# Low halves of the expert weights on VectorE in place of GpSimd, with the front lists reordered

## The chip, the cores and the metric

The kernel runs on one core of one Trainium2 chip. The metric is the time of the whole program on the device, in microseconds (us). A core has five engines that run their own lists of instructions in order and wait for each other by semaphores: TensorE (PE, matmuls; PEld is its weight load), VectorE (DVE), ScalarE (ACT), GpSimd (POOL) and SyncE (SP, which here issues transfers only).

## The reference

One layer: local attention, then a mixture of experts, on 4 x 1024 tokens of width 128.

```python
xp = layernorm(x) @ Wp.T + bp
q, k, v = heads of (xp @ Wq.T + bq) * scale, xp @ Wk.T + bk, xp @ Wv.T + bv     # 16 heads of 8
attn = softmax over the tokens s-1, s, s+1 (cyclic) of q . k
x = x + (sum of attn * v) @ Wo.T + bo
u = layernorm(x)
sel_w, sel_idx = top_k(softmax(u @ router_w.T + router_b), 2);  sel_w /= sel_w.sum()
ffn(u, w1, b1, w2, b2) = gelu(u @ w1.T + b1) @ w2.T + b2         # 128 -> 512 -> 128
x = x + ffn(u, shared) + sum over the 2 chosen of 8 experts of sel_w * ffn(u, expert)
```

## The kernel before

**Stages.** The front works through the four batches of 1024 tokens, overlapped: statistics and `norm1_half` (layernorm), `project` on TensorE with `evacuate` on ScalarE (8 uses per batch: transposed input, q, k, v in halves), `products` (q times the three neighbours' k, VectorE), `score`, `softmax_shift`, `exp_scores`, `softmax`, `probs_high` / `probs_low`, `spread_probs` (TensorE, 8 groups), `weigh` (VectorE, 8 groups), `out_project`, `residual`, `stats2`, `scale2`, `norm2_half`, `transpose2` / `transposed2`, `router`, `choose` (top 2), `rank` and `place` (the row where each token goes). Then GpSimd's `scatter(c)` writes the 2 x 1024 rows of batch c to `rows_by_expert` in DRAM with 16 indirect transfers. The shared expert runs on tiles of 512 tokens (`shared_up`, `shared_gelu`, `shared_split`, `shared_down`, `shared_out`, `shared_back`, `shared_add`), five of eight tiles in the front. Then a loop over 23 expert tiles of 512 rows (`slot_pe`, `slot_act`, `slot_dve`, `put_tile`, `load_tile`), then the last three shared tiles, then `token_sums` (8 groups of 512 tokens, two additions each, and a store to the output).

**Two halves of a number.** Every fp32 matmul of the feed-forward part is made of three fp32r matmuls: a high half, rounded by ScalarE, and a low half, value minus high half. The weights are split in the kernel: 18 pieces of 128x512, two of the shared expert and 16 of the experts. SyncE loads piece n into one of six raw buffers (`load_piece`, which waits until the low half of piece n - 6 is made, `raw_lo`), ScalarE makes the high half (`high_parts`, lines 663 to 673, signal `raw_hi`), GpSimd the low half (`low_part`, lines 499 to 502), and SyncE writes both halves to DRAM (`keep_parts`). `shared_gelu(0)` waits for all 18 (`raw_lo`), since the raw buffers are its own.

**Order.** Each engine's list is written out by hand as calls: GpSimd's at lines 562 to 601, ScalarE's from 742, VectorE's from 1099, TensorE's from 1426. An engine that waits holds up everything behind it in its list.

**Waits that the steps of the change meet.** `rows_ready(c)` on GpSimd waits for `norm2_half(c)`, `place(c)` (signal `routed`) and `gate(c)` (ScalarE, line 659); `scatter(c)` stands behind it. The row buffers are two: `norm2_half(c)`, `choose(c)` and `gate(c)` for c of 2 and 3 wait until all 16 transfers of `scatter(c - 2)` have landed. `add_bo(b)` (line 495) is a transfer on GpSimd's queue that adds the output bias to batch b, and `residual(b)` waits for it. `scale1` and `scale2(0)` make reciprocal roots by a power on GpSimd; `scale2(1)` to `(3)` are made on VectorE (line 948 on). SyncE waits for scatters 0 to 2, loads the rows of expert tiles 0 and 1 (line 433), stores four pads (line 449; 512 rows of 524 bytes each), loads the rows of tile 2 (after the gate values of tile 0, the first step of `slot_dve(-1)` on VectorE, which is the last entry of the front's list), stores four more pads, and goes on with `load_tile(0)`: weights of tile 2 and rows of tile 3. At `load_tile(2)` it waits for scatter(3). `token_sums(g)` waits for `y_in[g]`, the return of the experts' outputs (SyncE, line 476).

## Time and profile before

| | us |
|---|---|
| median of 3 runs | 378.43 |
| lowest, highest | 377.56, 380.01 |
| profiled execution, its own time | 379.1 |
| its span, first to last instruction | 377.4 |

| engine | busy us | share | instructions |
|---|---|---|---|
| TensorE | 316.2 | 84% | 1528 |
| VectorE | 283.7 | 75% | 764 |
| GpSimd | 209.4 | 56% | 217 |
| ScalarE | 201.1 | 53% | 364 |

The profile page cuts the span into 40 slices of 9.4 us. VectorE is busy 7 to 10 tenths in every slice from 47 to 170 us, TensorE 9 or more in every slice from 198 to 321 us, which is most of the loop over the expert tiles. In the front no engine is alone at its limit, so the shares don't say what a change there is worth: that is read from the chain of waits, which goes back from the last instruction to what released each step, and from the timelines of the engines. A timeline row gives the start, the length and the operation, with the number of instructions in it, and in brackets the idle time before it and what ended it.

### The profile page before, as it was taken

The page shows a single profiled execution, that of the slowest core. Times are in us where ns is not written, and L with a number is a line of the kernel's source. Part 1 is how long each engine was busy: PE and PEld are TensorE (multiplying, and loading weights), DVE is VectorE, ACT ScalarE, POOL GpSimd, SP SyncE. Part 2 cuts the span into 40 slices and gives each one's busy share as a digit, 9 for nine tenths or more (in the row PEclk, how much of TensorE's full clock was granted, in tenths as well). Part 3 has the DMA queues.
Part 4 walks back from the last instruction along what each step waited for, and adds up shares of the span by engine and source line. Part 5 has one row for each costly group of instructions (what it writes and reads, how often), then busy time and mean ns, then how long its engine had stood idle before and what let it go on. Part 6 is the DMA issues. An engine that isn't in the chain of part 4 may idle for free.

```text
span 377.4 us, 6150 instructions
## 1 busy us (share of the span) xinstructions
PE 316.2 (84%) x1528; PEld 243.5 (65%) x1528; DVE 283.7 (75%) x764; ACT 201.1 (53%) x364; POOL 209.4 (56%) x217
## 2 busy tenths in 40 slices
PE   2588995995995998978849999999999999779940
PEld 2334764862593976755638888888888888556730
DVE  2765779799799899996735787878787887744666
ACT  1374473742324225676334777767686868535620
POOL 7535056178854757778601666665656666667100
PEclk9999998899898798999869999999999999988995
DMA  6916069526432111639985878778787877300586
GB/s 160 303 49 167 3 184 338 202 72 230 91 141 99 59 43 45 217 85 207 162 276 144 267 237 254 240 227 249 230 242 216 262 230 211 124 1 2 179 304 187
DMA packets 50793, 65.46 MB, mean 173 GB/s; under 512 B 5692, under 2 KB 38975, under 8 KB 50768
## 3 DMA queue, kind: packets, MB, share of 16 engines
q1 hardware_dynamic: 44480, 54.21, 48.4%
q0 software_dynamic: 5568, 10.61, 10.0%
q10 hardware_dynamic: 720, 0.36, 0.5%
q8 instruction: 9, 0.15, 0.2%
q14 instruction: 16, 0.13, 0.1%
HBM read 43.76 MB, written 23.22 MB: 177 GB/s over the span
## 4 chain that ended last, share of the span: by engine, by line
PE 46%; DVE 11%; issue 4%; DMA 3%; ACT 2%; SPq 2%; DVEq 0%; ACTq 0%
PE bank L1538 5%; PE bank L1540 5%; PE bank L1539 5%; PE bank L1555 5%; PE bank L1553 5%; PE bank L1554 5%; DMA xs<-rows_by_expert 3%; PE bank L1521 3%; PE bank L1515 2%; DVE h_lo L1022 2%; DVE x_all L1277 1%; PE bank L1400 1%; PE bank L1402 1%; PE bank L1401 1%; PE bank L1416 1%
## 5 line engine op out<-in xcount | busy, mean ns | idle before, releaser
L615 POOL DMA_INDIRECT expert_outputs<-y_sb,y_row x92 | 95.7, 1040 | 68.7 <-DVE y_row L1247 47.6
L831 ACT ACTIVATE h_sb<-bank,b_tile 128x512 f32<-128x512 f32 x92 | 61.7, 700 | 49.6 <-PE bank L1555 47.1
L526 POOL DMA_INDIRECT rows_by_expert<-rows,pos x64 | 69.1, 1080 | 29.7 <-issue 17.7
L1263 DVE TENSOR_TENSOR h_lo<-h_sb,h_hi 128x512 fp32r<-128x512 f32 x92 | 63.3, 690 | 22.1 <-ACT h_hi L833 18.9
L1538 PE MATMUL bank<-work 128*128 128x512 f32 x92 | 40.3, 439 | 0.0
L1553 PE MATMUL bank<-h_hi,work 128*128 128x512 f32 x92 | 38.5, 419 | 0.0
L1539 PE MATMUL bank<-work 128*128 128x512 f32 x92 | 38.1, 414 | 0.0
L1540 PE MATMUL bank<-work 128*128 128x512 f32 x92 | 38.0, 413 | 0.0
L1555 PE MATMUL bank<-h_hi,work 128*128 128x512 f32 x92 | 37.0, 402 | 0.0
L1554 PE MATMUL bank<-h_lo,work 128*128 128x512 f32 x92 | 36.6, 398 | 0.0
L833 ACT ACTIVATE h_hi<-bank,b_tile 128x512 fp32r<-128x512 f32 x46 | 31.9, 694 | 0.0
L1316 PE MATMUL bank<-arena,wcomb 128*128 128x512 f32 x48 | 27.2, 688 | 2.3 <-ACT arena L723 2.3
L1261 DVE CAST h_hi<-h_sb 128x512 fp32r<-128x512 f32 x46 | 19.8, 430 | 11.3 <-PE bank L1555 9.6
L694 ACT ACTIVATE h_sb<-bank,sb_sb 128x512 f32<-128x512 f32 x32 | 21.7, 697 | 10.7 <-PE bank L1402 9.2
L1327 PE MATMUL bank<-arena,score_mask 128*128 128x384 f32 x64 | 23.4, 514 | 3.3 <-DVE soft L893 2.2
L697 ACT ACTIVATE h_hi<-bank,sb_sb 128x512 fp32r<-128x512 f32 x26 | 18.1, 695 | 13.8 <-PE bank L1418 13.8
L725 ACT ACTIVATE arena<-bank,bcomb 128x512 f32<-128x512 f32 x24 | 16.3, 684 | 14.4 <-PE bank L1316 14.1
L1347 PE MATMUL bank<-attn_sb,arena 128*128 128x128 f32 x192 | 23.4, 279 | 0.0
L1347 PEld LDWEIGHTS bank<-attn_sb,arena 128*128 128x128 f32 x192 | 22.9, 195 | 0.6 <-issue 0.5
L1022 DVE TENSOR_TENSOR h_lo<-h_sb,h_hi 128x512 fp32r<-128x512 f32 x32 | 21.2, 687 | 0.7 <-ACT h_hi L697 0.2
L1540 PEld LDWEIGHTS bank<-work 128*128 128x128 f32 x92 | 18.6, 202 | 4.5
L1244 DVE SCALAR_TENSOR_TENSOR y_sb<-y_gate,bank 128x512 f32<-128x512 f32 x23 | 15.7, 681 | 7.1 <-PE bank L1521 5.6
(182 smaller groups left out, 701.4 us busy)
## 6 DMA issues: line engine op xcount, KB each, us to landing
work<-expert_weights SPq DMA_DIRECT2D x46, 512.0 KB, 3.9
expert_weights<-work SPq DMA_DIRECT2D x16, 512.0 KB, 4.1
xs<-rows_by_expert SPq DMA_DIRECT2D x23, 262.0 KB
arena<-expert_outputs SPq DMA_DIRECT2D x6, 512.0 KB, 6.3
h_sb<-ew_t SPq DMA_DIRECT2D x10, 256.0 KB, 4.3
rows_by_expert<-pad_rows SPq DMA_DIRECT2D x9, 262.0 KB, 6.4
x_all<-x SPq DMA_DIRECT2D x4, 512.0 KB, 5.3
x_all<-bo POOLq DMA_DIRECT2D x4, 512.0 KB, 6.6
```

Source lines behind the costliest of these rows:

```text
L526: g.indirect_dma_start(xg[:, :], bass.IndirectOffsetOnAxis(ap=pos[:, c * TB + t:c * TB + t + 1], axis=0), rows[c % 2][:, t, :], None).then ...
L615: g.indirect_dma_start(yg[:, :], bass.IndirectOffsetOnAxis(ap=y_row[par][:, j:j + 1], axis=0), y_sb[par][:, j, :], None, bounds_check=last ...
L831: last = a.activation(h_sb[:, c, :], bank[UP[c]][:, :], ACT.Gelu_apprx_tanh, bias=bias)
L833: last = a.activation(h_hi[:, c, :], bank[UP[c]][:, :], ACT.Gelu_apprx_tanh, bias=bias)
L1263: v.tensor_tensor(h_lo[:, c, :], h_sb[:, c, :], h_hi[:, c, :].bitcast(fp32), ALU.subtract).then_inc(ph.h_lo, 1)
L1347: last = m.matmul(bank[5 + half][:, t * D:(t + 1) * D], weighted[half][:, n, t * P:(t + 1) * P], wo_sb, start=(n == 0), stop=(n == NEIGH - 1))
L1538: m.matmul(to, w_hi, hi, start=True, stop=False)
L1539: m.matmul(to, w_hi, lo, start=False, stop=False)
L1540: m.matmul(to, w_lo, hi, start=False, stop=True).then_inc(ph.up, 1)
L1553: m.matmul(bank[DOWN][:, :], w_hi, h_hi[:, c, :], start=(c == 0), stop=False)
L1554: m.matmul(bank[DOWN][:, :], w_hi, h_lo[:, c, :], start=False, stop=False)
L1555: m.matmul(bank[DOWN][:, :], w_lo, h_hi[:, c, :], start=False, stop=(c == FC - 1))\
```

## The change

The 18 low halves of the weights are made by VectorE and no longer by GpSimd, by the same subtraction. The lists of GpSimd, ScalarE, VectorE and TensorE ahead of the expert loop are written in a new order. Near the end the sums of token groups 0 and 1, not of group 0 alone, stand ahead of the last `shared_add`. Nothing else differs; SyncE's code is as before.

```diff
--- before.py
+++ after.py
@@ -496,11 +496,6 @@
                             bo.rearrange("(a n) -> a n", a=1).to_broadcast([P, TB * D]),
                             accum_op=ALU.add).then_inc(bo_added[b], 16)
 
-            def low_part(n):
-                _, hi, lo = raw_piece(n)
-                pool.wait_ge(raw_hi, n + 1)
-                g.tensor_tensor(lo, raw[n % RAWS], hi.bitcast(fp32), ALU.subtract).then_inc(raw_lo, 1)
-
             def scale1(b):
 
                 cols = slice(b * TB, (b + 1) * TB)
@@ -559,39 +554,22 @@
             g.memset(used[:, :], 0.0)
             g.memset(ends[:, :, :], 0.0).then_inc(const_ready, 1)
 
-            pieces = iter(range(WEIGHT_PIECES))
-
-            def low_parts(n):
-                for _ in range(n):
-                    low_part(next(pieces))
-
             scale1(0)
             add_bo(0)
             scale1(1)
-            low_parts(1)
             link(g.memset(pad_rows[:, :, :], 0.0))
+            add_bo(1)
             scale1(2)
-            add_bo(1)
-            low_parts(2)
             scale1(3)
-            low_parts(1)
             link(g.memset(pad_rows[:, :, D:D + 1], float(PAD_TOKEN)))
-            low_parts(1)
+            scale2(0)
             add_bo(2)
             g.memset(pad_rows[:, :, D + 1:D + 2], -1.0).then_inc(pad_ready, 1)
-            low_parts(1)
-            scale2(0)
-            low_parts(5)
             number_rows(0)
             rows_ready(0)
-            scatter(0, range(0, 1))
-            low_parts(4)
-            scatter(0, range(1, 5))
+            scatter(0, range(0, 4))
             add_bo(3)
-            scatter(0, range(5, 7))
-            low_parts(2)
-            scatter(0, range(7, 8))
-            low_parts(1)
+            scatter(0, range(4, 8))
             number_rows(1)
             rows_ready(1)
             scatter(1, range(0, 8))
@@ -739,71 +717,78 @@
                 act.wait_ge(shifted, c + 1)
                 a.activation(soft[:, :, :], soft[:, :, :], ACT.Exp).then_inc(exps, 1)
 
-            evacuate(0, range(0, 2))
-            high_parts(2)
-            evacuate(0, range(2, 7))
+            evacuate(0, range(0, 3))
+            high_parts(1)
+            evacuate(0, range(3, 7))
             high_parts(1)
             norm1_half(1, 0)
             evacuate(0, range(7, 8))
+            high_parts(1)
             norm1_half(1, 1)
-            evacuate(1, range(0, 1))
+            evacuate(1, range(0, 2))
             exp_scores(0)
-            evacuate(1, range(1, 3))
+            evacuate(1, range(2, 4))
             probs_high(0)
-            evacuate(1, range(3, 7))
+            evacuate(1, range(4, 5))
+            high_parts(1)
+            evacuate(1, range(5, 6))
             norm1_half(2, 0)
             norm1_half(2, 1)
+            evacuate(1, range(6, 8))
             high_parts(2)
-            evacuate(1, range(7, 8))
+            exp_scores(1)
+            evacuate(2, range(0, 1))
             high_parts(1)
-            exp_scores(1)
-            evacuate(2, range(0, 2))
+            evacuate(2, range(1, 2))
             probs_high(1)
-            high_parts(1)
             evacuate(2, range(2, 4))
+            norm1_half(3, 0)
             high_parts(1)
             evacuate(2, range(4, 5))
-            high_parts(2)
-            evacuate(2, range(5, 7))
-            transposed2(0, (0, 1,))
+            high_parts(1)
+            transposed2(0, (0,))
+            evacuate(2, range(5, 6))
+            transposed2(0, (1,))
+            evacuate(2, range(6, 7))
+            high_parts(1)
             evacuate(2, range(7, 8))
-            high_parts(1)
-            norm1_half(3, 0)
             norm1_half(3, 1)
             high_parts(1)
-            evacuate(3, range(0, 1))
-            gate(0)
-            evacuate(3, range(1, 2))
+            evacuate(3, range(0, 2))
             high_parts(1)
             evacuate(3, range(2, 4))
+            high_parts(1)
+            evacuate(3, range(4, 6))
             high_parts(2)
-            evacuate(3, range(4, 6))
             transposed2(1, (0,))
             exp_scores(2)
-            transposed2(1, (1,))
-            evacuate(3, range(6, 7))
             probs_high(2)
             high_parts(1)
             exp_scores(3)
+            gate(0)
+            evacuate(3, range(6, 7))
+            high_parts(1)
+            transposed2(1, (1,))
+            high_parts(1)
+            load_function(ACT.Gelu_apprx_tanh)
             evacuate(3, range(7, 8))
-            high_parts(1)
             probs_high(3)
-            load_function(ACT.Gelu_apprx_tanh)
+            act.wait_ge(bias_in, 16 * 3)
+            shared_gelu(0, (0,))
             gate(1)
-            high_parts(1)
-            act.wait_ge(bias_in, 16 * 3)
-            shared_gelu(0, (0, 1, 2,))
+            shared_gelu(0, (1, 2,))
             transposed2(2, (0, 1,))
             shared_gelu(0, (3,))
-            shared_gelu(1, (0, 1,))
+            shared_gelu(1, (0,))
             gate(2)
-            shared_gelu(1, (2,))
+            shared_gelu(1, (1, 2,))
+            transposed2(3, (0,))
             shared_out(0)
-            transposed2(3, (0, 1,))
+            transposed2(3, (1,))
             shared_gelu(1, (3,))
             shared_gelu(2, (0, 1, 2, 3,))
+            gate(3)
             shared_out(1)
-            gate(3)
             shared_gelu(3, (0, 1, 2, 3,))
             shared_out(2)
             shared_gelu(4, (0, 1, 2,))
@@ -973,6 +958,16 @@
                 v.tensor_tensor(xt_lo[:, cols], bank[5 + j][:, :], xt_hi[:, cols].bitcast(fp32), ALU.subtract)\
                     .then_inc(xt_lo_done, 1)
 
+            pieces = iter(range(WEIGHT_PIECES))
+
+            def low_parts(many):
+
+                for _ in range(many):
+                    n = next(pieces)
+                    _, hi, lo = raw_piece(n)
+                    dve.wait_ge(raw_hi, n + 1)
+                    v.tensor_tensor(lo, raw[n % RAWS], hi.bitcast(fp32), ALU.subtract).then_inc(raw_lo, 1)
+
             over = lambda m: m[:, :].unsqueeze(2).to_broadcast([P, TB, EXPERTS])
             by_expert = lambda m: m[:, :].unsqueeze(1).to_broadcast([P, TB, EXPERTS])
 
@@ -1110,81 +1105,103 @@
             stats1_batch(2)
             shift1(1)
             stats1_batch(3)
+            low_parts(1)
             dve.wait_ge(const_ready, 1)
             products(0, 0)
+            low_parts(1)
             products(0, 1)
             softmax_shift(0)
             softmax(0)
             probs_low(0)
-            weigh(0, 0, 1, 2, 3)
+            low_parts(1)
+            shift1(2)
+            weigh(0, 0, 1, 2)
+            shift1(3)
+            weigh(0, 3, 4, 5)
             products(1, 0)
             products(1, 1)
+            weigh(0, 6)
             residual(0, 0)
-            weigh(0, 4)
-            shift1(2)
-            weigh(0, 5)
+            low_parts(1)
             stats2(0, 0)
-            shift1(3)
-            weigh(0, 6, 7)
+            low_parts(1)
+            weigh(0, 7)
             softmax_shift(1)
+            low_parts(1)
             softmax(1)
             residual(0, 1)
             probs_low(1)
             stats2(0, 1)
+            low_parts(1)
             weigh(1, 0, 1, 2)
             norm2_half(0, 0)
+            norm2_half(0, 1)
             weigh(1, 3)
-            norm2_half(0, 1)
+            low_parts(1)
+            transposed2(0, 0)
             weigh(1, 4)
-            transposed2(0, 0)
-            weigh(1, 5)
             transposed2(0, 1)
             products(2, 0)
+            weigh(1, 5)
+            low_parts(1)
             weigh(1, 6)
             choose(0)
             weigh(1, 7)
             residual(1, 0)
             place(0)
+            stats2(1, 0)
             products(2, 1)
+            low_parts(1)
             residual(1, 1)
-            stats2(1, 0)
+            low_parts(1)
             stats2(1, 1)
+            low_parts(1)
             scale2(1)
             norm2_half(1, 0)
-            norm2_half(1, 1)
             products(3, 0)
             softmax_shift(2)
+            low_parts(1)
             products(3, 1)
             softmax(2)
+            norm2_half(1, 1)
+            probs_low(2)
+            low_parts(1)
+            softmax_shift(3)
+            weigh(2, 0)
             transposed2(1, 0)
-            probs_low(2)
-            softmax_shift(3)
-            weigh(2, 0, 1, 2, 3, 4)
+            weigh(2, 1, 2)
+            low_parts(1)
+            weigh(2, 3)
             transposed2(1, 1)
-            weigh(2, 5, 6)
+            low_parts(1)
             softmax(3)
+            weigh(2, 4, 5)
             residual(2, 0)
+            low_parts(1)
+            stats2(2, 0)
+            weigh(2, 6)
+            low_parts(1)
             weigh(2, 7)
             probs_low(3)
-            stats2(2, 0)
             choose(1)
             residual(2, 1)
-            weigh(3, 0)
+            weigh(3, 0, 1)
             stats2(2, 1)
             place(1)
+            weigh(3, 2)
             scale2(2)
+            weigh(3, 3)
             norm2_half(2, 0)
-            weigh(3, 1, 2)
+            shared_split(0, 0)
             norm2_half(2, 1)
-            weigh(3, 3)
             transposed2(2, 0)
-            weigh(3, 4, 5)
-            shared_split(0, 0, 1, 2)
+            shared_split(0, 1, 2)
+            weigh(3, 4)
             transposed2(2, 1)
+            weigh(3, 5)
             shared_split(0, 3)
-            weigh(3, 6)
             residual(3, 0)
-            weigh(3, 7)
+            weigh(3, 6, 7)
             stats2(3, 0)
             choose(2)
             residual(3, 1)
@@ -1195,25 +1212,23 @@
             norm2_half(3, 1)
             shared_split(1, 0, 1)
             transposed2(3, 0)
+            shared_split(1, 2)
             transposed2(3, 1)
             early_tables()
             shared_add(0)
-            shared_split(1, 2, 3)
+            shared_split(1, 3)
             choose(3)
             shared_split(2, 0)
             place(3)
-            shared_split(2, 1, 2)
             expert_ends()
-            shared_split(2, 3)
             slot_biases(0, EARLY)
-            shared_split(3, 0)
+            shared_split(2, 1, 2, 3)
             shared_add(1)
-            shared_split(3, 1, 2)
             late_tables()
-            shared_add(2)
-            shared_split(3, 3)
+            shared_split(3, 0, 1, 2, 3)
             shared_split(4, 0)
             slot_biases(EARLY, SLOT_TILES - EARLY)
+            shared_add(2)
             shared_split(4, 1, 2, 3)
 
             def slot_dve(dve, i, par, half):
@@ -1282,9 +1297,9 @@
             for i in range(SH_BEFORE + 1, SH_TILES):
                 shared_split(i)
                 shared_add(i - 1)
-            token_sums(0)
+            token_sums(0, 1)
             shared_add(SH_TILES - 1)
-            token_sums(*range(1, Y_GROUPS))
+            token_sums(*range(2, Y_GROUPS))
 
 
         @block.tensor
@@ -1426,15 +1441,15 @@
-            project(1, range(0, 5))
+            project(1, range(0, 6))
             spread_probs(0, 0, 1)
-            project(1, range(5, 6))
+            project(1, range(6, 7))
             spread_probs(0, 2, 3)
-            project(1, range(6, 8))
+            project(1, range(7, 8))
+            spread_probs(0, 4, 5)
             out_project(0, 0)
-            spread_probs(0, 4, 5)
+            spread_probs(0, 6, 7)
             score(1, 0)
-            spread_probs(0, 6, 7)
...
@@ -1460,44 +1476,45 @@
             score(2, 0)
             project(3, range(4, 6))
             score(2, 1)
+            transpose2(1, 0)
             project(3, range(6, 7))
-            transpose2(1, 0, 1)
             score(3, 0)
             score(3, 1)
-            spread_probs(2, 0, 1)
             project(3, range(7, 8))
-            spread_probs(2, 2, 3, 4, 5, 6)
+            spread_probs(2, 0, 1, 2)
+            transpose2(1, 1)
+            spread_probs(2, 3, 4)
             out_project(2, 0)
-            spread_probs(2, 7)
...
-            shared_up(0, 3)
-            spread_probs(3, 3, 4)
-            transpose2(2, 1)
-            spread_probs(3, 5)
+            shared_up(0, 1)
+            spread_probs(3, 3)
+            shared_up(0, 2, 3)
+            spread_probs(3, 4, 5)
+            transpose2(2, 0, 1)
             out_project(3, 0)
             spread_probs(3, 6, 7)
             router(2)
             out_project(3, 1)
-            shared_up(1, 0)
             rank(2)
-            shared_up(1, 1, 2, 3)
+            shared_up(1, 0, 1, 2, 3)
...
```

## Rows read from the trace of the kernel before

**Rows 1.** The chain of waits in order of time: start, length, what; from 174 us.
```profile
174.28 0.40 SPq L432
...
182.49 11.27 DMA xs<-rows_by_expert
```

**Rows 2.** Timeline of GpSimd (start, length, operation): two trains of low parts.
```profile
58.16 4.93 POOL L502 TENSOR_TENSOR work<-h_sb,work 128x512 fp32r<-128x512 f32 x4
...
82.35 3.71 POOL L502 TENSOR_TENSOR work<-h_sb,work 128x512 fp32r<-128x512 f32 x3
```

**Rows 3.** Timeline of VectorE at the ends of the steps named.
```profile
56.01 1.79 DVE L923 TENSOR_TENSOR arena<-bank,arena 128x384 f32<-128x384 f32 x3
58.22 4.95 DVE L965 TENSOR_SCALAR rows<-x_all,mv,rstd 128x128 f32<-128x128 f32 x4 [0.42 <-POOL rstd L515]
...
63.56 1.10 DVE L965 TENSOR_SCALAR rows<-x_all,mv,rstd 128x128 f32<-128x128 f32 x4
...
77.03 1.76 DVE L912 TENSOR_TENSOR arena<-arena 128x1536 f32<-128x1536 f32 x1
...
81.65 4.45 DVE L948 TENSOR_SCALAR neg_half<-mv 128x8 f32<-128x8 f32 x1
...
93.27 1.75 DVE L912 TENSOR_TENSOR arena<-arena 128x1536 f32<-128x1536 f32 x1
...
117.47 0.21 DVE L1011 TENSOR_REDUCE pos<-sel 128x8 int32<-128x64 f32 x1
...
120.28 1.12 DVE L965 TENSOR_SCALAR rows<-x_all,mv,rstd 128x128 f32<-128x128 f32 x4
...
127.14 1.89 DVE L1022 TENSOR_TENSOR h_lo<-h_sb,h_hi 128x512 fp32r<-128x512 f32 x3
...
142.00 2.14 DVE L965 TENSOR_SCALAR rows<-x_all,mv,rstd 128x128 f32<-128x128 f32 x8
...
173.63 0.22 DVE L1226 SCALAR_TENSOR_TENSOR y_rows<-xs,slot_expert 128x4 int32<-128x4 f32 x1
```

**Rows 4.** All instructions of lines 948 and 965: durations in ns, min/median/max.
```profile
L948 DVE TENSOR_SCALAR neg_half<-mv x3: 172/172/4447, 81.7 to 139.5; 128x8 f32<-128x8 f32 x3
...
L965 DVE TENSOR_SCALAR rows<-x_all,mv,rstd x32: 331/342/1302, 58.2 to 143.8; 128x128 f32<-128x128 f32 x32
```

**Rows 5.** Waits of VectorE, 21 to 174 us: total us, times, longest.
```profile
DVE top L892 <- PE bank L1327: 7.8, 3, 3.9
...
DVE lg L982 <- PE bank L1370: 1.2, 1, 1.2
```

**Rows 6.** Timeline of GpSimd: scatters, and the transfer of `add_bo(3)`.
```profile
93.43 2.42 POOL L526 DMA_INDIRECT rows_by_expert<-rows,pos  x1 [0.30 <-issue]
...
98.37 1.02 POOL L495 DMA_DIRECT2D x_all<-bo  x1
...
137.82 0.96 POOL L526 DMA_INDIRECT rows_by_expert<-rows,pos  x1 [0.31 <-issue]
...
142.44 1.01 POOL L526 DMA_INDIRECT rows_by_expert<-rows,pos  x1 [3.44 <-ACT rows L659]
...
145.02 1.16 POOL L526 DMA_INDIRECT rows_by_expert<-rows,pos  x1 [0.30 <-issue]
...
162.51 1.50 POOL L526 DMA_INDIRECT rows_by_expert<-rows,pos  x1 [0.30 <-issue]
```

**Rows 7.** Timeline of ScalarE: the exponential of batch 3.
```profile
101.63 0.52 ACT L740 ACTIVATE soft<-soft 128x384 f32<-128x384 f32 x1 [3.46 <-DVE soft L893]
```

**Rows 8.** Timeline of SyncE's issues: rows of tiles 0 and 1; experts' outputs.
```profile
166.12 1.95 SPq L433 DMA_DIRECT2D xs<-rows_by_expert  x2
...
352.33 4.54 SPq L476 DMA_DIRECT2D arena<-expert_outputs  x6
```

**Rows 9.** Timeline of VectorE at the end: last `shared_add` and last sum.
```profile
364.65 0.69 DVE L1028 TENSOR_TENSOR x_all<-bank,x_all 128x512 f32<-128x512 f32 x1 [2.15 <-PE bank L1423]
...
373.95 0.69 DVE L1279 TENSOR_TENSOR x_all<-rows,x_all 128x512 f32<-128x512 f32 x1
```

More of the change, by code:

```diff
@@ L1446, in _ @@
             spread_probs(1, 3)
+            transpose2(0, 0)
+            spread_probs(1, 4)
+            transpose2(0, 1)
             project(2, range(6, 7))
-            transpose2(0, 0)
-            spread_probs(1, 4, 5)
-            transpose2(0, 1)
+            spread_probs(1, 5)
+            project(2, range(7, 8))
+            router(0)
             spread_probs(1, 6)
-            project(2, range(7, 8))
+            out_project(1, 0)
             spread_probs(1, 7)
-            router(0)
-            out_project(1, 0)
             project(3, range(0, 2))
@@ L1462, in _ @@
             score(2, 1)
+            transpose2(1, 0)
             project(3, range(6, 7))
-            transpose2(1, 0, 1)
             score(3, 0)
             score(3, 1)
-            spread_probs(2, 0, 1)
             project(3, range(7, 8))
-            spread_probs(2, 2, 3, 4, 5, 6)
+            spread_probs(2, 0, 1, 2)
+            transpose2(1, 1)
+            spread_probs(2, 3, 4)
             out_project(2, 0)
-            spread_probs(2, 7)
+            spread_probs(2, 5, 6, 7)
             router(1)
-            spread_probs(3, 0)
+            shared_up(0, 0)
             out_project(2, 1)
-            spread_probs(3, 1)
+            spread_probs(3, 0, 1)
             rank(1)
-            shared_up(0, 0, 1)
             spread_probs(3, 2)
-            shared_up(0, 2)
-            transpose2(2, 0)
-            shared_up(0, 3)
-            spread_probs(3, 3, 4)
-            transpose2(2, 1)
-            spread_probs(3, 5)
+            shared_up(0, 1)
[3 more added lines that the diff above has]
+            transpose2(2, 0, 1)
             out_project(3, 0)
@@ L1488, in _ @@
             out_project(3, 1)
-            shared_up(1, 0)
             rank(2)
-            shared_up(1, 1, 2, 3)
+            shared_up(1, 0, 1, 2, 3)
             shared_down(0, 0, 1, 2, 3)
-            transpose2(3, 0, 1)
-            shared_up(2, 0, 1, 2, 3)
+            transpose2(3, 0)
+            shared_up(2, 0)
+            transpose2(3, 1)
+            shared_up(2, 1, 2)
+            router(3)
+            shared_up(2, 3)
             shared_back(0)
-            router(3)
             shared_down(1, 0, 1, 2, 3)
-            shared_up(3, 0, 1)
+            shared_up(3, 0)
             rank(3)
-            shared_up(3, 2, 3)
+            shared_up(3, 1, 2, 3)
             shared_back(1)
```

## The prediction

> **What bounds the kernel now.** I read the chain of waits first. Its last part is a loop in which TensorE hardly waits, and the change leaves that loop alone. The end is therefore set by when the loop gets going, and by the tail. Going back from the loop's first long stretch at 193.8, the chain is: TensorE waited for the rows of expert tile 3, whose transfer took 11.3 us; SyncE issued it at 182.5, behind four pad stores; SyncE had stood until 174.3 for the gate values of VectorE's `slot_dve(-1)` [rows 1]. The timeline of VectorE shows that step at 173.6, at the very end of the hand-written list [rows 3]. From 57 us on this list has few holes; the largest group of its waits from 21 to 174 us is 7.8 us before three `softmax_shift`s, 5.7 of it before 50 us [rows 3, 5]. The front is bound by VectorE's list, and beside it by GpSimd's 64 scatters, which VectorE waits for in turn (`norm2_half(c)` and `choose(c)` for c of 2 and 3 wait until `scatter(c - 2)` has landed).
>
> The second thing to see is a stall that no wait explains. VectorE's four operations of `norm2_half(0, 0)` take 4.95 us, where the four of the second half take 1.10, and one of 8 columns in `scale2(1)` takes 4.45 in place of 0.17. Both end as a train of four `low_part`s on GpSimd ends, 58.16 to 63.09 and 81.12 to 86.06 [rows 2, 3, 4]. VectorE stands still for 3.85 + 4.28 = 8.1 us.
>
> **The change part by part.**
>
> *The low parts.* GpSimd loses 18 operations of about 1.3 us. VectorE gains 18 subtractions of 128x512, and it already does the same subtraction in line 1022: three in 1.89, so 0.6 us each and 10.8 in all [rows 3]. GpSimd then has no tensor work beside `norm2_half` and `scale2(1)`, so the 8.1 us stall goes. The net price is 2.7 us of VectorE time before any hole is filled. Bounds: 8.1 saved to 0 saved (if the stall were not caused by these operations).
>
> The Trainium skill, page "SBUF — State Buffer", section "Who interferes with whom", says that VectorE's two-port operations and any GpSimd operation lock each other out for a whole instruction. The trace agrees: VectorE advanced by about one operation per `low_part`, its slowest 1.30 us [rows 4].
>
> *VectorE's list, by differences against before.* Up to the third `weigh(1, ...)` seven low parts come in. Before, that stretch ended at 57.8 [rows 3]. The low parts stand in holes: before the first `products`, under the scores of batch 0 (3.9 us of waiting), behind `probs_low(0)`, under the exponentials. `shift1(2)` now comes early, which lets ScalarE go on. Against that ScalarE evacuates one use more ahead of `probs_high(0)`, and TensorE projects one more ahead of the first spread. I take 4.2 us of added work as fully hidden; bare of cover it would cost 4.2. So 57.8 stays.
>
> From there to the end of `place(0)` it was 77.0 - 57.8 = 19.2 us. Take off the stall (3.85) and, by choice, 1.9 of short waits behind it, since TensorE no longer has to catch up (the wait for the router was 1.2 of them [rows 5]); add two low parts (1.2). That gives 14.65; I take 14.5, so `place(0)` ends at 72.3.
>
> From there to the end of `softmax_shift(3)`, which ScalarE's exponential follows at once, it was 101.6 - 77.0 = 24.6 [rows 3, 7]. Take off the stall (4.28), 2.1 of the 7.8 us for scores and `transposed2(1, 0)`, which moves behind it (0.6); add five low parts (3.0). That gives 20.6, so 92.9, nine us earlier than before.
>
> To the end of `place(1)` it was 117.7 - 101.6 = 16.1. Add four low parts (2.4), the moved `transposed2` (0.6) and `weigh(3, 1)` (0.5), less 0.5 of waits: 19.1, so 112.0, six earlier.
>
> *The gate of batch 0 and the scatters.* Here six us are not all kept. ScalarE's `gate(0)` moves from between the evacuations of batch 3 to behind `exp_scores(3)`, and `rows_ready(0)` on GpSimd waits for it. Scatter(0) started right behind `place(0)`; now it starts after the softmax shift (92.9), the exponential (0.5) and the gate (0.2): about 93.5 [rows 7]. Queued behind that wait on GpSimd are all 64 scatters and `add_bo(3)`. A scatter takes 0.96 + 0.31 = 1.27 us, so 16 take 20.3; `add_bo(3)` adds 1.3. The four low parts that now run beside it on VectorE cost something. Bounds per low part: 0, and the whole 0.68 of the operation, since a scatter that began beside a 1.75 us VectorE multiplication of two SBUF operands took 2.42 in place of 0.96, until that multiplication was over. The nearest row is a scatter beside the same subtraction in line 1022: 1.16, so 0.2 each [rows 3, 6]. Sum 22.4, so the last scatter of batch 0 is issued at 115.9. Landing took 166.1 - 164.0 = 2.1 [rows 6, 8]: 118.0.
>
> The same page of the Trainium skill, same section, reports a probe in which `tensor_tensor` did not stall descriptor generation; by that the four would cost nothing and the sum below would be 0.8 us better. The 2.42 us row speaks against it.
>
> VectorE reaches `norm2_half(2, 0)` at 112.0 + 3.5 (two weighings, `scale2(2)`) = 115.5 and waits 2.5 us. Late behind it are TensorE's `transpose2(2)` and the shared splits. Before it started this step at 120.3, 2.8 us behind the end of `place(1)` [rows 3]. Scatter(1) follows without a hole: `place(1)` and `gate(1)` are ready. It runs 116.1 to 136.4 and has landed at 138.5. VectorE needed 142.0 - 120.3 = 21.7 from one step to the next; less three weighings that are moved ahead (1.5) and some 1.4 of waits for TensorE it would get there at 118.0 + 18.8 = 136.8, and waits 1.7. It starts at 138.5, against 142.0 [rows 3]: 3.5 gained.
>
> From there to `slot_dve(-1)` the work is the same in another order: 173.6 - 142.0 = 31.6. I add 0.5 for the earlier places of `shared_add(0)` and `rank(3)`, where TensorE may be just late. So 170.6, a gain of 3.0. Scatter(2) starts by `gate(2)`, now one shared chunk earlier on ScalarE, at about 136.8 against 142.4, and ends 5.6 earlier, so SyncE's row loads and first four pads go out in time. The 20.2 us from 173.6 to 193.8 (loads, pads, the crowded transfer) I take over unchanged. Bounds: if the queue is emptier because the first pads and scatter(3) are six us earlier, 5.3 more could be won, all of TensorE's wait for that transfer; if it is as crowded and the order of issue worse, nothing is won. Front: 3.0.
>
> *The tail.* `token_sums(1)` moves ahead of the last `shared_add`. VectorE waited 2.15 us there [rows 9], and the two additions take 1.32 (14 from 365.26 to 374.6). Group 1's rows were asked for at about 353 [rows 8], nine us before. So 1.3 us are taken off the end; at worst nothing, if those rows are late.
>
> **Sum.** 3.0 + 1.3 = 4.3 us. The profiled execution took 379.1 with a span of 377.4: now 374.8 with 373.1. The median of the runs shown is 0.7 lower, 378.4, which gives 374.1.
>
> **The rivals.**
>
> *The front gains nothing* (waits that I don't see take the 3.0 us: a low part now blocks VectorE when ScalarE's high part or the piece's load is late, and everything in its list stands behind it). For: 18 new places to wait, each fed by ScalarE and SyncE. Against: each piece's high part stands well ahead in ScalarE's list. Only the tail is left: 377.1.
>
> *More is won* because rows of tile 3 land sooner. Half of the 5.3: 371.5. For: scatter(3) and the pads end earlier. Against: the second four pads still wait for VectorE's gates.
>
> *Slower: the scatters become the bound.* Everything behind 93.5 hangs on `gate(0)`. Each us by which `exp_scores(3)` is later goes through 32 scatters to `norm2_half(3, 0)` one for one. The front's gain is gone at 96.5, the whole at 97.8; at the old time of `exp_scores(3)` (101.6, gate 102.2) the result is 374.1 + 8.7 = 382.8 [rows 7]. For: `gate(0)` is wanted at 75 us and queued behind a step that was at 101.6. Against: from the forecast there are 4 us of room.
>
> *The move doesn't remove the stall*: 374.1 + 8.1 = 382.2. Against: the two ends coincide to 0.1 us, twice.
>
> **How the numbers follow.** Forecast 0.47 (own range 372.3 to 375.6), more won 0.13, nothing at the front 0.25, scatters bound 0.11, stall stays 0.04. About 1% (3.8 us) is what a measurement of this kernel can tell from no change; the forecast lies just beyond it. Faster by over 1% (below 374.6): 0.37 of the forecast's share and 0.13 of the next, 0.50. Slower (above 382.2): 0.10 of the last two. Within: 0.40. The range from 371.0 to 379.5 leaves out the last two cases and the lower end of the second.
>
> **What would show it.** `norm2_half` and `scale2(1)` without an operation over 1 us; `place(0)` ended near 72 and `place(1)` near 112; scatter(0) from about 93; VectorE waiting for scatters before `norm2_half(2)` and `(3)`; tile 3's transposes near 190.8; 12 additions, not 14, behind the last `shared_add`. I am wrong if `softmax_shift(3)` ends after 96, or if low parts on VectorE wait for ScalarE by more than 2 us in all.

## The result, and the profile after

The changed kernel takes 372.84 us (median of 4 runs, 371.92 to 373.47) where the kernel before takes 378.66 (4 runs on the same chip): ratio 0.984, interval 0.9805 to 0.9867. The forecast was 374.1. The profiled execution took 372.4 us with a span of 370.4: 7.0 us of span less, where the sum had 4.3.

The page of the kernel after: busy times, and the lines and engines of the chain that ended last.
```profile
span 370.4 us, 6153 instructions
...
PE 312.7 (84%) x1528; PEld 240.3 (65%) x1528; DVE 284.9 (77%) x782; ACT 200.4 (54%) x364; POOL 184.7 (50%) x199
...
PE 52%; DVE 19%; POOL 11%; issue 8%; DMA 3%; ACT 3%; SPq 2%; DVEq 0%; POOLq 0%; ACTq 0%
```
GpSimd has 11% of the chain, most of it (8%) by its scatters, for which VectorE waits. All durations of the two lines that stalled [rows 4], min/median/max in ns, two answers:
```profile
L933 DVE TENSOR_SCALAR neg_half<-mv x3: 160/166/171, 77.2 to 132.9; 128x8 f32<-128x8 f32 x3
...
L950 DVE TENSOR_SCALAR rows<-x_all,mv,rstd x32: 337/342/442, 56.9 to 138.6; 128x128 f32<-128x128 f32 x32
```
The longest was 4447 and 1302 ns, and is 171 and 442. VectorE's timeline at the ends of the steps [rows 3, 9]:
```profile
56.86 2.15 DVE L950 TENSOR_SCALAR rows<-x_all,mv,rstd 128x128 f32<-128x128 f32 x8
...
70.66 0.21 DVE L1006 TENSOR_REDUCE pos<-sel 128x8 int32<-128x64 f32 x1
...
90.47 0.56 DVE L878 TENSOR_TENSOR soft<-bank,top 128x384 f32<-128x384 f32 x1
...
109.97 0.21 DVE L1006 TENSOR_REDUCE pos<-sel 128x8 int32<-128x64 f32 x1
...
115.70 1.11 DVE L950 TENSOR_SCALAR rows<-x_all,mv,rstd 128x128 f32<-128x128 f32 x4 [1.98 <-DMA rows_by_expert<-rows,pos]
...
136.78 1.47 DVE L950 TENSOR_SCALAR rows<-x_all,mv,rstd 128x128 f32<-128x128 f32 x5 [1.36 <-DMA rows_by_expert<-rows,pos]
...
168.77 0.22 DVE L1241 SCALAR_TENSOR_TENSOR y_rows<-xs,slot_expert 128x4 int32<-128x4 f32 x1
...
359.00 0.69 DVE L1023 TENSOR_TENSOR x_all<-bank,x_all 128x512 f32<-128x512 f32 x1 [0.83 <-PE bank L1438]
...
366.96 0.69 DVE L1294 TENSOR_TENSOR x_all<-rows,x_all 128x512 f32<-128x512 f32 x1
```
GpSimd's timeline: the first and the last of the 16 scatters of batch 0 [rows 6].
```profile
92.62 1.12 POOL L521 DMA_INDIRECT rows_by_expert<-rows,pos  x1 [34.60 <-ACT rows L637]
...
113.35 0.97 POOL L521 DMA_INDIRECT rows_by_expert<-rows,pos  x1 [0.30 <-issue]
```
And the chain of waits from SyncE's issue of the rows of tile 3 [rows 1]:
```profile
177.92 10.19 DMA xs<-rows_by_expert
188.15 1.12 PE bank L1532 x4
```
From there to the last `shared_add` both kernels take 170.85 us (193.80 to 364.65, 188.15 to 359.00). So the loop gave nothing, and in these two profiles the front gave 5.65 and the tail 1.34. That the two agree to the last digit is chance: in the profiles below the same stretch takes 168.5 to 170.9 us. How VectorE won its time in the first half of the front is seen in one stretch, 21 to 93 us, before and after (length, busy time with instructions, clock, DMA share, GB/s; two answers):
```profile
21.00:93.00 72.00, 55.75 (x136) 0.95 0.49 159
```
```profile
21.00:93.00 72.00, 62.37 (x154) 1.00 0.46 146
```
Before, 8.1 of the 55.75 us were stall (the time by which operations ran longer than alone, beside GpSimd's), so 47.6 were its own work. After, 14 low parts, 0.60 apart and 0.68 long, are 8.4 to 9.5 of the 62.37, so 52.9 to 54.0. It is 5.2 us or more further in its list, although it carries the low parts: it lost the stall, and its idle time in the stretch fell from 16.2 to 9.6 us.

### The profile page after: what moved, and what is told of

It is laid out like the page before. It is cut to its first block, busy times and chain, and to the rows that moved or that the text cites. A ratio compares the mean times of both kernels' runs of the same rounds, so it can differ in the third digit from the quotient of the medians.

```text
span 370.4 us, 6153 instructions
## 1 busy us (share of the span) xinstructions
PE 312.7 (84%) x1528; PEld 240.3 (65%) x1528; DVE 284.9 (77%) x782; ACT 200.4 (54%) x364; POOL 184.7 (50%) x199
## 4 chain that ended last, share of the span: by engine, by line
PE 52%; DVE 19%; POOL 11%; issue 8%; DMA 3%; ACT 3%; SPq 2%; DVEq 0%; POOLq 0%; ACTq 0%
POOL rows_by_expert L521 8%; PE bank L1555 6%; PE bank L1556 6%; PE bank L1557 6%; PE bank L1572 5%; PE bank L1570 5%; PE bank L1571 5%; PE bank L1331 4%; PE bank L1538 3%; PE bank L1342 3%; DMA xs<-rows_by_expert 3%; PE bank L1532 3%; DVE h_lo L1017 2%; DVE arena L897 2%; DVE work L969 1%
## 5 line engine op out<-in xcount | busy, mean ns | idle before, releaser
L521 POOL DMA_INDIRECT rows_by_expert<-rows,pos x64 | 66.5, 1038 | 53.7 <-ACT rows L637 34.6
L672 ACT ACTIVATE h_sb<-bank,sb_sb 128x512 f32<-128x512 f32 x32 | 21.7, 697 | 17.5 <-PE bank L1417 15.6
L1276 DVE CAST h_hi<-h_sb 128x512 fp32r<-128x512 f32 x46 | 19.6, 426 | 11.8 <-PE bank L1572 10.2
L1331 PE MATMUL bank<-arena,wcomb 128*128 128x512 f32 x48 | 25.3, 644 | 1.6 <-ACT arena L701 1.6
L1362 PE MATMUL bank<-attn_sb,arena 128*128 128x128 f32 x192 | 25.4, 293 | 0.9 <-DVE arena L908 0.9
L1362 PEld LDWEIGHTS bank<-attn_sb,arena 128*128 128x128 f32 x192 | 24.4, 207 | 2.1 <-DVE arena L908 2.0
L1342 PE MATMUL bank<-arena,score_mask 128*128 128x384 f32 x64 | 21.7, 487 | 2.4 <-DVE soft L878 1.3
L703 ACT ACTIVATE arena<-bank,bcomb 128x512 f32<-128x512 f32 x24 | 16.2, 683 | 11.1 <-PE bank L1331 6.9
```

The source lines that it names most:

```text
L521: g.indirect_dma_start(xg[:, :], bass.IndirectOffsetOnAxis(ap=pos[:, c * TB + t:c * TB + t + 1], axis=0), rows[c % 2][:, t, :], None).then ...
L1331: last = m.matmul(to[:, :], wcomb[:, w * D:(w + 1) * D], xnt[:, (j % 2) * 512:(j % 2 + 1) * 512], start=True, stop=True)
L1362: last = m.matmul(bank[5 + half][:, t * D:(t + 1) * D], weighted[half][:, n, t * P:(t + 1) * P], wo_sb, start=(n == 0), stop=(n == NEIGH - 1))
```

## The experiments

The kernels ran in three sets: e1 to e4, e5 to e8, and the four with no number. Each ratio is to the kernel before on the same chip, which took 377.1 us in the first set, 378.9 in the second and 381.0 in the last. The table gives starts in us: of VectorE's `norm2_half(0, 0)`, the last reduction of `place(0)`, the reduction of `softmax_shift(3)`, GpSimd's first scatter, `norm2_half(2, 0)`, `norm2_half(3, 0)`, `slot_dve(-1)`, TensorE's transposes of tile 3 ("loop"), and the span.

| kernel | n2h(0) | place(0) | shift(3) | scatter | n2h(2) | n2h(3) | slot | loop | span |
|---|---|---|---|---|---|---|---|---|---|
| before | 58.2 | 76.7 | 100.5 | 77.9 | 120.3 | 142.0 | 173.6 | 193.8 | 377.4 |
| after | 56.9 | 70.7 | 89.9 | 92.6 | 115.7 | 136.8 | 168.8 | 188.2 | 370.4 |
| after_again | 57.1 | 70.9 | 90.1 | 92.9 | 116.3 | 137.2 | 169.3 | 189.4 | 369.3 |
| e4_trains_held | 57.2 | 72.0 | 91.6 | 73.3 | 115.6 | 137.6 | 169.3 | 189.1 | 372.2 |
| e3_lows_old_order | 58.4 | 72.6 | 92.8 | 73.8 | 115.3 | 136.5 | 168.2 | 188.5 | 371.5 |
| move_and_tail_old_order | 57.7 | 71.9 | 92.1 | 73.1 | 114.0 | 135.3 | 166.9 | 190.3 | 371.9 |
| e5_lows_back | 57.9 | 78.8 | 96.6 | 99.7 | 125.0 | 146.5 | 180.0 | 198.6 | 380.1 |
| e6_lows_back_held | 57.4 | 71.8 | 90.6 | 96.7 | 122.1 | 143.2 | 176.4 | 196.2 | 378.4 |
| e7_gate0_early | 57.5 | 71.3 | 90.7 | 72.5 | 114.8 | 135.6 | 169.1 | 187.7 | 369.3 |
| gate0_early_again | 56.7 | 70.5 | 89.9 | 71.8 | 113.5 | 134.1 | 167.7 | 189.2 | 370.7 |
| e8_gate0_late | 57.7 | 71.4 | 90.7 | 97.1 | 120.6 | 141.8 | 173.8 | 193.0 | 373.9 |
| lows_twice | 59.8 | 74.8 | 97.6 | 100.4 | 125.2 | 145.8 | 179.3 | 201.8 | 383.3 |

**The tail alone, taken out and put in.** Expected of the first:

> The changed kernel with the sums of token group 1 put back behind the last shared addition. If the tail's step is worth what its timeline says (two additions of 1.3 us in a hole), this is 1.3 us slower than the changed kernel: 374.1 us. If the store at the end hides it, the same: 372.8.

```diff
-            token_sums(0, 1)
+            token_sums(0)
...
-            token_sums(*range(2, Y_GROUPS))
+            token_sums(*range(1, Y_GROUPS))
```
Measured: 373.14 us, ratio 0.988 (0.985 to 0.9906). The expected times were for the chip of the first result; by the ratios this is 1.6 us slower than the change, with intervals that overlap. And the same edit backwards in the kernel before:

> The kernel before with the tail's step alone. Theory: 1.3 us off, 377.3 us, 0.9965 of before. Rival (the transfers at the end set the time): 378.6.

Measured: 376.67 us, ratio 0.9986 (0.9966 to 1.0005). VectorE's timeline at the last `shared_add` of the first and of the second:
```profile
357.03 0.69 DVE L1023 TENSOR_TENSOR x_all<-bank,x_all 128x512 f32<-128x512 f32 x1 [2.15 <-PE bank L1438]
```
```profile
364.28 0.69 DVE L1028 TENSOR_TENSOR x_all<-bank,x_all 128x512 f32<-128x512 f32 x1 [0.84 <-PE bank L1423]
```
The wait is 2.15 with one group ahead of it and 0.84 with two, as the two additions of 0.66 us apiece demand. To the end of the span it is 375.7 - 364.3 = 11.4 us where it was 377.4 - 364.65 = 12.75. So the step works in either kernel, at 1.3 us in a profile; timed alone it is 0.5 (interval to 1.3), which I can't tell from 1.3 or from nothing.

**The stall alone taken away.** All work stays where it was; GpSimd only holds two trains until VectorE's operations are over.

> The kernel before with two waits added on GpSimd: its train of five low parts starts only behind norm2_half(0), the one of four only behind norm2_half(1). All work stays where it was; only the overlap with VectorE's tensor_scalar operations goes. Theory of the stall: those run at 0.34 and 0.17 us again, the front is 4 to 7 us shorter, 372 to 375 us. Rival (VectorE waits for something else there, or the time is lost again behind it): 378 to 379 us.

```diff
             scale2(0)
+            pool.wait_ge(norm2, 2)
             low_parts(5)
...
             scatter(0, range(0, 1))
+            pool.wait_ge(norm2, 4)
             low_parts(4)
```
Measured: 373.66 us, ratio 0.9895 (0.9862 to 0.9927). The two stalled places, VectorE's timeline:
```profile
57.23 1.12 DVE L967 TENSOR_SCALAR rows<-x_all,mv,rstd 128x128 f32<-128x128 f32 x4 [0.41 <-POOL rstd L515]
...
78.16 0.17 DVE L950 TENSOR_SCALAR neg_half<-mv 128x8 f32<-128x8 f32 x1
```
4.95 and 4.45 us are 1.12 and 0.17. Two waits give 4 us of the change's 6, and of the 4.6 that the move alone gives below: for that much the low parts need not go to VectorE, they must only not run beside these operations. That the trains cause the stall is hereby shown. A part of it only moves, though. The held train now runs beside `choose(0)`, VectorE's timeline:
```profile
65.19 1.30 DVE L988 TENSOR_TENSOR cand<-lg,m 128x64 f32<-128x64 f32 x1
66.53 1.21 DVE L989 TENSOR_TENSOR cand<-cand,rank_weight 128x64 f32<-128x64 f32 x1
```
In the change these two take 0.22 and 0.23 us. Up to the end of `softmax_shift(3)` VectorE does the same operations as before in 4.8 us less of busy time, not in 8.1 less.

**The move without the new order.** GpSimd's 18 low parts go out, and VectorE gets 18 beside the same steps as in the change; the first two are shown.

> The kernel before with the 18 low parts on VectorE, put in beside the same steps as in the change, and otherwise the old order. Theory of the stall (8.1 us of VectorE are given back, 10.8 added, some 5 to 7 of them in holes): front 2 to 4 us shorter, 375 to 377 us. Rival (the new order makes the gain; VectorE's added work must be paid in the old one): 381 to 385 us.

```diff
-            low_parts(5)
...
             dve.wait_ge(const_ready, 1)
+            low_parts(1)
             products(0, 0)
+            low_parts(1)
```
Measured: 372.99 us, ratio 0.9877 (0.9844 to 0.991), 4.6 us less than before where I expected 2 to 4, and like e1_sums_as_before, which has the new order and the same tail. And with the tail's step as well:

> The order of the kernel before on every list, the 18 low parts on VectorE beside the same steps as in the change, and groups 0 and 1 ahead of the last shared_add. Theory (reordering adds nothing; moving the low parts and the tail step are the whole gain): the time of the changed kernel within 0.7 us, 371.8 to 373.2. Rival (the new order carries part of it): at least 1.5 us above the changed kernel, 374 to 376. Its profile then has the last shared_add to the end of the span in about 11.4 us, and the scatters of block 0 spread from about 74 to 99 us.

Measured: 374.79 us, ratio 0.9847 (0.9814 to 0.988), beside 374.15 and 0.9831 (0.9806 to 0.9856) for the changed kernel on that chip:

> The changed kernel as it is, on the chip on which the three kernels below run, so that they can be set against it directly. Expected from its first runs and their interval: 371.7 to 373.5 us, 0.981 to 0.987 of the kernel before.

By the medians the new order of all lists brings 0.6 us. That is less than these runs can tell; their intervals leave room for about 2. Its profile has a surprise: `slot_dve(-1)` is 2.4 us earlier than in after_again, and the loop 0.9 later. More on this below.

**The new order without the move.** VectorE's 18 low parts go out of the changed kernel, and GpSimd gets its own back, in other portions than before (16 ahead of the first scatter in place of 11). The largest portion is shown:

> The changed kernel with its new order, but the 18 low parts made by GpSimd again, as soon as their high parts are there (its two last behind the first scatters). Theory of the stall: VectorE is rid of 10.8 us of subtractions but meets GpSimd's low parts in norm2_half and scale2(1), one to one operation; with two to six of those meetings of 1.2 us the front is as with the change or up to 5 us shorter: 368 to 373 us. Rival (the new order is only good with the low parts on VectorE): 376 us or more.

```diff
             scale2(0)
             add_bo(2)
             g.memset(pad_rows[:, :, D + 1:D + 2], -1.0).then_inc(pad_ready, 1)
+            low_parts(10)
             number_rows(0)
```
Measured: 381.41 us, ratio 1.0046 (1.002 to 1.0071), 8 to 13 us above what I expected and where the rival had it (376 or more). The new order with GpSimd's old portions was not run, so how much of this is the portions stays open.

The same with the trains held back as in e4_trains_held:

> As the last, with GpSimd's low parts held: the second train waits for norm2_half(0), the third for norm2_half(1). No meeting with VectorE's tensor_scalar operations is left, and VectorE has 10.8 us less to do before gate(0). Theory (VectorE's list sets when gate(0) comes, and that sets the scatters): softmax_shift(3) 5 to 8 us earlier, near 85, end 4 to 7 us below the change, 366 to 369 us. Rival (TensorE and ScalarE set the front once VectorE is relieved, or the third train delays the scatters): within 1.5 us of the change.

```diff
+            pool.wait_ge(norm2, 2)
+            low_parts(5)
+            pool.wait_ge(norm2, 4)
+            low_parts(5)
```
Measured: 377.31 us, ratio 0.9962 (0.9931 to 0.9993), again 8 to 11 us above, and above the rival's range too (within 1.5 of the change). VectorE's timeline of the first, where `norm2_half(0)` should take 2.14:
```profile
57.85 6.51 DVE L967 TENSOR_SCALAR rows<-x_all,mv,rstd 128x128 f32<-128x128 f32 x8 [0.41 <-POOL rstd L515]
```
GpSimd's timeline of the second, trains behind which its scatters queue:
```profile
59.63 6.51 POOL L502 TENSOR_TENSOR work<-h_sb,work 128x512 fp32r<-128x512 f32 x4 [1.08 <-DVE rows L970]
...
91.28 4.99 POOL L502 TENSOR_TENSOR work<-h_sb,work 128x512 fp32r<-128x512 f32 x4
...
96.74 1.12 POOL L526 DMA_INDIRECT rows_by_expert<-rows,pos  x1 [0.30 <-POOL rows L520]
```

Without the low parts VectorE had to be faster, and was not: its step `softmax_shift(3)` stands at 90.6, in the change at 89.9. Two groups of its instructions from 21 to 93 us, in e6_lows_back_held and in the change (count, busy us, mean ns, idle before it):
```profile
L917 DVE TENSOR_TENSOR arena<-arena 128x1536 f32<-128x1536 f32 x8 | 15.0, 1901 | 3.1 <-ACT arena L734 3.1
...
L992 DVE TENSOR_TENSOR cand<-cand,rank_weight 128x64 f32<-128x64 f32 x2 | 1.4, 713 | 0.1
```
```profile
L897 DVE TENSOR_TENSOR arena<-arena 128x1536 f32<-128x1536 f32 x8 | 13.9, 1752 | 0.7 <-ACT arena L714 0.7
...
L982 DVE TENSOR_TENSOR cand<-cand,rank_weight 128x64 f32<-128x64 f32 x2 | 0.5, 228 | 0.1
```
And its busy time there:
```profile
21.00:93.00 72.00, 57.50 (x138) 0.98 0.41 125
```
It is busy for 57.5 us in place of 62.4, only 4.9 less for 14 low parts (8.4 to 9.5) less, so its other operations got slower by about four; set side by side, the 212 others up to the end of `softmax_shift(3)` take 3.4 us more than in the change. And its waits sum to 12.6 us in place of 8.0. The saving went about half into operations that run longer beside GpSimd's trains and half into waits, most of them for ScalarE and TensorE. Then the trains delay what GpSimd has next: scatter(0) starts at 96.7, though its gate's inputs were there at 92.4, as ScalarE's 0.20 us at 92.16 shows, and runs to 120.6. `place(1)` ends at 109.9, no later than in the change (110.2), and VectorE then waits for these scatters:
```profile
122.11 1.25 DVE L970 TENSOR_SCALAR rows<-x_all,mv,rstd 128x128 f32<-128x128 f32 x4 [8.67 <-DMA rows_by_expert<-rows,pos]
```
My error was to take VectorE's list as a sum of prices, and GpSimd's queue as free.

**The gate of batch 0.** Moved later on ScalarE, and moved earlier, behind `evacuate(3, range(0, 2))`:

> The changed kernel with gate(0) 3.6 us later, behind the table load. Theory (all scatters hang on gate(0), one for one): end 3 to 4 us above the change, 376 to 377 us, VectorE's two waits together some 4 us longer. Rival (there is room): the change's time within 1 us.

```diff
-            gate(0)
             evacuate(3, range(6, 7))
...
             load_function(ACT.Gelu_apprx_tanh)
+            gate(0)
             evacuate(3, range(7, 8))
```
Measured: 376.70 us, ratio 0.9939 (0.9915 to 0.9962). GpSimd's first scatter and VectorE's wait for the last of batch 0:
```profile
97.07 1.12 POOL L521 DMA_INDIRECT rows_by_expert<-rows,pos  x1 [38.26 <-ACT rows L637]
```
```profile
120.58 1.12 DVE L950 TENSOR_SCALAR rows<-x_all,mv,rstd 128x128 f32<-128x128 f32 x4 [5.35 <-DMA rows_by_expert<-rows,pos]
```
4.45 us later at the first scatter, 4.9 at `norm2_half(2, 0)`, 5.0 at `norm2_half(3, 0)` and `slot_dve(-1)`, 4.8 at the loop: one for one, as the rival of the scatters had it. Of the 4.45 this profile was 0.8 late already at `softmax_shift(3)`; by the timed ratios the whole is 3.9 us, as expected.

> The changed kernel with gate(0) on ScalarE ahead, behind the evacuation of batch 3's transposed input, so that scatter(0) starts right behind place(0). Theory (VectorE's waits for the scatters, 2.0 and 1.4 us in the changed kernel, go; its list alone is then the bound): 1 to 3 us below the change, 370 to 372 us. Rival (the scatters are hidden anyway): the same within 0.5 us.

Measured: 371.26 us, ratio 0.978 (0.972 to 0.9848). Once more, beside the changed kernel:

> The changed kernel with gate(0) right behind evacuate(3, range(0, 2)) on ScalarE once more, beside the changed kernel. If what it showed (371.26 us) is a gain over the change, it lies 1 to 2 us below the changed kernel here and its interval lies wholly below that kernel's time: 370.5 to 371.5. Rival: the place of gate(0), once it is not late, gives nothing beyond the change, because the list of VectorE and late products of TensorE set the pace instead: within 0.7 us of the changed kernel.

Measured: 372.48 us, ratio 0.9777 (0.9752 to 0.9803), 1.7 below after_again. The sign is the same in both, and the intervals of the last set lie just apart (0.9803 and 0.9806); the ranges of the single times overlap (371.91 to 373.70, 371.39 to 375.31). This is the fastest version tried, by an amount that the runs hardly separate. VectorE's waits from 93 to 172 us in e7_gate0_early:
```profile
DVE x_all L917 <- PE bank L1362: 2.9, 2, 2.3
...
DVE slot_at L1000 <- PE bank L1397: 1.7, 1, 1.7
```
With the scatters off the path, it waits for TensorE instead, so `slot_dve(-1)` gains nothing or 1.5 us (169.1 and 167.7; 168.8 and 169.3 in the change).

**More VectorE work at the same places.** Each of the 18 low parts is done twice.

> The changed kernel with each of the 18 low parts on VectorE computed twice, the second behind the first: 18 times 0.68 us or 12.3 us of further VectorE work ahead of the expert loop, at the very places where the change put such work. Theory (the low parts lie where VectorE would wait for the gate of block 0, for TensorE or for a transfer anyway, so that a first portion of such work costs nothing): norm2_half of blocks 2 and 3 start 0 to 5 us later than in the change, and the time is 373 to 378 us. Rival (VectorE's list is the bound of the front, so each microsecond put on it lengthens it): 10 to 12 us later at every step, 383 to 385 us.

```diff
+                    link(v.tensor_tensor(lo, raw[n % RAWS], hi.bitcast(fp32), ALU.subtract))
                     v.tensor_tensor(lo, raw[n % RAWS], hi.bitcast(fp32), ALU.subtract).then_inc(raw_lo, 1)
```
Measured: 384.85 us, ratio 1.0094 (1.0074 to 1.0115), 10.7 above after_again: my theory of holes falls, and the rival stands for the time, though not at every step. Beside after_again, seven doubled parts ahead of `norm2_half(0, 0)` (about 5 us at 0.71 each) make it 2.7 later, nine ahead of the end of `place(0)` 3.9, fourteen ahead of `softmax_shift(3)` 7.5. So some 2.4 us of cover is left ahead of 57 us, and from there on each part costs its whole length. All 18 make `place(1)` 10.8 later (121.27 in place of 110.50), and `norm2_half(2, 0)` 8.8 later, since the wait of 1.94 that stood before it in after_again is gone. Taking the low parts off VectorE and onto GpSimd left `place(1)` where it was (e6_lows_back_held), putting more on costs nearly all of it: it fits that the list is about as full as its neighbours allow. Less work on VectorE with none added to GpSimd was not tried.

## Why the prediction was right

The direction, the mechanism and most points were right; the size was 1.3 us short in the median and 2.7 in the span.

- *What bounds it.* VectorE's list and the scatters set the front, and the loop is untouched.
- *The stall goes.* Right to the row, and e4_trains_held shows that the trains make it and that holding them alone is worth 4 us. The rival that it stays is out. One reading was too simple: VectorE advanced by about one operation per low part in `norm2_half(0, 0)`, but not in `scale2(1)`, where one single operation took 4.45 us, from 81.65 until the last of the train's low parts had ended at 86.06.
- *Up to the third `weigh(1, ...)`.* I took the 4.2 us as hidden and had 57.8; it ends where `norm2_half(0)` starts, 56.9. Here the step was 0.9 short: VectorE's list gained on itself although seven operations came in.
- *`place(0)`, `softmax_shift(3)`, `place(1)`.* 72.3, 92.9 and 112.0 were forecast; they ended at 70.9, 91.0 and 110.2. The lengths of the stretches from 57 us on were 14.0, 20.2 and 19.1 against 14.5, 20.6 and 19.1.
- *The scatters.* First at 93.5, measured 92.6; 22.4 us for 16 and `add_bo(3)`, measured 21.7 (92.62 to 114.32); landed in 1.4 and not in 2.1. The term of 0.8 for low parts beside them was too large: the four scatters that ran beside low parts took 0.97 to 1.14 us, about 0.4 in all above the 0.97 of the others, and the longest of the 16 took 1.22. The probe of the Trainium skill, page "SBUF — State Buffer", section "Who interferes with whom", by which such a subtraction doesn't stall descriptor generation, fits these rows; it does not fit the first scatter of e7_gate0_early, 2.55 us long, with a 1.74 us product of two SBUF operands beside it and a low part after that. (The 2.42 us scatter of the kernel before did not end with its product, as the prediction had it, but 0.83 us behind it.)
- *`norm2_half(2, 0)` and `(3, 0)`.* 118.0 and 138.5 with waits of 2.5 and 1.7, measured 115.7 and 136.8 with 1.98 and 1.36: the chain through the scatters was right and came 2 us sooner, the sum of the three points above.
- *To `slot_dve(-1)`.* 32.1 forecast, 32.0 measured.
- *The crowded transfer.* I took it over unchanged (11.3); it took 10.2 here, and that is the last 0.8 of the front (20.2 us to the loop forecast, 19.4 measured). That lies within chance: with the same front it took 11.3 in after_again and 8.2 in e1_sums_as_before.
- *The tail.* 1.3 forecast, 1.34 measured (9.99 - 8.65, from the last `shared_add` to the end of the last sum).
- *The rivals.* "The scatters become the bound" was the right mechanism, one for one (e8_gate0_late), but its point of decision lay too early. The front's gain was to be gone with the first scatter at 96.5; at 97.07 there were still 0.8 us of it, because the forecast of the front was 2.7 us short. "More is won" was half right: 0.8 of it by the transfer, and that by luck, the rest before. "The front gains nothing" is out: no low part waits for ScalarE.

What I had no right to: the prediction prices 18 moved operations against the stall and speaks of the order of the lists as part of the gain. The order adds nothing that these runs can measure (move_and_tail_old_order), and the move is only one way to be rid of the stall (e4_trains_held).

## What to carry to other kernels

Where an operation of 128 by 8 takes 4 us beside a train on another engine, first try a wait that holds the train behind it: two such waits gave two thirds of what the whole change gave. But look at what the train meets then. Moving work to an engine whose list sets the pace can pay if that engine's stall goes with it, but price it from both sides, for the cover is used up once (here by the first 12 us or so of low parts; the next 12 cost 11). And look at every queue behind a step that is moved later: the scatters followed `gate(0)` one for one.

## What the runs showed of the hardware

The two engines slow each other both ways. In e6_lows_back_held the first four low parts of the held train took 6.51 us in place of 4.93 [rows 2]; one of them, beside a product of VectorE, took 2.80 us. And of VectorE's two 128 by 64 products shown above one took 1.20 us, so that the mean is 713 ns in place of 228.

The second thing I had not expected is what looks like a floor under the front. Issue, and length of the transfer, of the rows of tile 3 in the chains of e1_sums_as_before, after_again, gate0_early_again and move_and_tail_old_order:
```profile
178.72 8.18 DMA xs<-rows_by_expert
```
```profile
178.09 11.30 DMA xs<-rows_by_expert
```
```profile
176.60 12.52 DMA xs<-rows_by_expert
```
```profile
175.69 14.55 DMA xs<-rows_by_expert
```
They land at 186.9, 189.4, 189.1 and 190.2: of these, the one issued earliest lands last, and in the other kernels with an issue at 177.4 to 178.3 it lands between 187.7 and 189.0. But the first two have the same front, instruction for instruction, and lie 2.5 us apart, so three of the four landings differ by no more than one kernel does from profile to profile, and the last by little more. The stretch from 174 to 190 us in the changed kernel (length, then busy time and instructions of each engine, clock, DMA share, GB/s):
```profile
174.00:190.00 16.00, 9.56 (x35) 7.68 (x36) 10.08 (x25) 6.61 (x11) 4.66 (x5) 0.78 1.15 219
```
The DMA engines are taken up wholly there (share 1.15), and it fits that a gain of VectorE to below 169 us does not reach the loop; that it can't is not shown. Nor was it tried whether the pads and the two pieces of expert weights around the transfer delay it. It stays open, and it is where I would look next.
